# The 192 features contracted as 128 + 64 rows, with the 64-row parts of two results on the two halves of the array

## What was changed

The features are split as 128 + 64. The first 128 rows are one matmul over the whole array. The last 64 features are held twice, in partitions 0 to 63 and 64 to 127, and the 64-row parts of two neighbouring results are issued one behind the other, one from the lower half of the partitions, the other from the upper. A turn writes the 64 features to partitions 0 to 63 as a transpose, and to 64 to 127 as a matmul with the identity. In the expert stages all six up results now have a bank each, the turns share one bank where they had two, and the two down results share one bank and are copied out together.

```diff
+        def turn_rows(pe, bank, col, src):
+            pe.transpose(PS[0:D2, bank, col:col + P], src, ident[:, :])
+            return pe.matmul(PS[D2:P, bank, col:col + P], src, ident[:, :], start=True, stop=True)
+
+        def rest(a, odd):
+            return a[D2 * odd:D2 * (odd + 1)]
...
         def ln_pe(pe, n):
...
-                    last = pe.transpose(PS[0:DH, j, q * P:(q + 1) * P], XT[:, b, k * DH:(k + 1) * DH], ident[:, :])
+                    if k:
+                        last = turn_rows(pe, j, q * P, XT[:, b, P:D])
+                    else:
+                        last = pe.transpose(PS[:, j, q * P:(q + 1) * P], XT[:, b, 0:P], ident[:, :])
...
         def qkv_pe(pe, l, n):
+            def project(j, k):
+                g, qk, ch = job(j)
+                col = (1 - qk) * D + ch * DH
+                w, x = wqkv[l][:, k, col:col + DH], XN[:, k, g * G:(g + 1) * G]
+                if k:
+                    w, x = rest(w, j % 2), rest(x, j % 2)
+                return pe.matmul(PS[0:DH, j % 4, :], w, x, start=k == 0, stop=k == 1)
...
-                for k in range(DC):
-                    last = pe.matmul(PS[0:DH, j % 4, :], wqkv[l][:, k, col:col + DH], XN[:, k, g * G:(g + 1) * G],
-                                     start=k == 0, stop=k == 1)
-                last.then_inc(sem("qk_projected"), 1)
+                project(j, 0)
+                if j % 2:
+                    project(j - 1, 1).then_inc(sem("qk_projected"), 1)
+                    project(j, 1).then_inc(sem("qk_projected"), 1)
... (the V product, the router, the dense MLP's up product and the state-space input likewise, in pairs)
         def moe_pe(pe, l):
             def turn(i, x):
...
-                for k in range(DC):
-                    for r in range(2):
-                        last = pe.transpose(PS[0:DH, s, k * R + r * P:k * R + (r + 1) * P], XIN[:, s, r, k * DH:(k + 1) * DH], ident[:, :])
+                for r in range(2):
+                    pe.transpose(PS[:, 0, r * P:(r + 1) * P], XIN[:, s, r, 0:P], ident[:, :])
+                for r in range(2):
+                    last = turn_rows(pe, 0, R + r * P, XIN[:, s, r, P:D])
...
             def up(i, x):
...
                 for f in range(FC):
-                    n = 6 * x + f
-                    if not (isinstance(i, int) and 12 * i + n < 4):
-                        pe.wait_ge(sem("mlp_gelu"), 12 * i + n - 3)
-                    for k in range(DC):
-                        last = pe.matmul(PS[:, 2 + n % 4, 0:R], W1s[:, s, k, f * P:(f + 1) * P], XTT[:, s, k, :], start=k == 0, stop=k == 1)
-                    last.then_inc(sem("mlp_up"), 1)
+                    if not is0(i, x, 1):
+                        pe.wait_ge(sem("mlp_gelu"), 12 * i + 6 * (x - 1) + f + 1)
+                    pe.matmul(PS[:, 1 + f, 0:R], W1s[:, s, f * P:(f + 1) * P], XTT[:, s, 0, :], start=True, stop=False)
+                for f in range(FC):
+                    pe.matmul(PS[:, 1 + f, 0:R], w1_rest(s, f), rest(XTT[:, s, 1, :], f % 2), start=False, stop=True).then_inc(sem("mlp_up"), 1)
```

More of the change, by code:

```diff
@@ L17 @@
 DC, DH = 2, 96
+D2 = D - P
 G = 512
@@ L38 @@
 C96 = {}
-for _n in ("bq0", "bk0", "ln1_g", "ln1_b", "bq1", "bk1", "ln2_g", "ln2_b"):
+for _n in ("bq0", "bk0", "bq1", "bk1"):
     C96[_n] = 2 * len(C96)
 N96 = 2 * len(C96)
-C128 = {"b_in": 0, "conv_b": 3, "conv_w": 6, "mlp_b1": 18}
-N128 = 24
+C128 = {"b_in": 0, "conv_b": 3, "conv_w": 6, "mlp_b1": 18, "ln1_g": 24, "ln1_b": 26, "ln2_g": 28, "ln2_b": 30}
+N128 = 32
 ROW = {"bv0": 0, "bv1": D, "bo0": 2 * D, "bo1": 3 * D, "b_out": 4 * D, "mlp_b2": 5 * D, "norm_w": 6 * D, "bs": 7 * D, "gb": 7 * D + E0}
@@ L105, in build @@
         H = sb("H", [P, NB, D], F32)
-        XN = sb("XN", [DH, DC, T], F32)
+        XN = sb("XN", [P, DC, T], F32)
         c96 = sb("c96", [DH, N96], F32)
@@ L113, in build @@
         projT = sb("projT", [BASIN, D], F32)
-        wqkv = [sb(f"wqkv{l}", [DH, DC, 3 * D], F32) for l in range(2)]
+        wqkv = [sb(f"wqkv{l}", [P, DC, 3 * D], F32) for l in range(2)]
         wo = [sb(f"wo{l}", [DH, DC, D], F32) for l in range(2)]
-        wr = [sb(f"wr{l}", [DH, DC, E], F32) for l, E in enumerate((E0, E1))]
+        wr = [sb(f"wr{l}", [P, DC, E], F32) for l, E in enumerate((E0, E1))]
         b2 = [sb(f"b2{l}", [E, D], F32) for l, E in enumerate((E0, E1))]
@@ L122, in build @@
         order = sb("order", [P, E0], F32)
-        w_in = sb("w_in", [DH, DC, DI + NS], F32)
+        w_in = sb("w_in", [P, DC, DI + NS], F32)
         w_x = sb("w_x", [P, IC, 72], F32)
@@ L181, in build @@
         mark = cur[0] = max(cur[0], os_at + 8 * G)
-        W1s = at([DH, 2, DC, FF], F32, 4096)
+        W1s = at([P, 2, FF + FF // 2], F32, 4096)
         W2s = at([P, 2, FC, D], F32)
@@ L205, in build @@
         XIN = at([P, 2, 2, D], F32)
-        XTT = at([DH, 2, DC, R], F32)
+        XTT = at([P, 2, DC, R], F32)
         YB = at([P, 2, 2, D], F32)
@@ L361, in ln_act @@
                 act.wait_ge(sem("ln_turned"), j + 1)
-                dst, src = XN[:, k, g * G:(g + 1) * G], PS[0:DH, j, :]
+                dst, src = XN[:, k, g * G:(g + 1) * G], PS[:, j, :]
                 if gain is None:
@@ L365, in ln_act @@
                 else:
-                    ins = act.activation(dst, src, ACT.Identity, scale=c96[:, C96[gain] + k:C96[gain] + k + 1],
-                                         bias=c96[:, C96[bias] + k:C96[bias] + k + 1])
+                    ins = act.activation(dst, src, ACT.Identity, scale=c128[:, C128[gain] + k:C128[gain] + k + 1],
+                                         bias=c128[:, C128[bias] + k:C128[bias] + k + 1])
                 ins.then_inc(sem("ln_done"), 1)
@@ L385, in qkv_pe, with project_v @@
         def qkv_pe(pe, l, n):
+            def project(j, k):
[5 more added lines that the diff above has]
+                return pe.matmul(PS[0:DH, j % 4, :], w, x, start=k == 0, stop=k == 1)
+            def project_v(b, k):
+                x, w = XN[:, k, b * P:(b + 1) * P], wqkv[l][:, k, 2 * D:3 * D]
+                if k:
+                    x, w = rest(x, b % 2), rest(w, b % 2)
+                return pe.matmul(PS[:, 4 + b % 4, 0:D], x, w, start=k == 0, stop=k == 1)
             for j in range(NJ):
-                g, qk, ch = job(j)
-                pe.wait_ge(sem("ln_done"), max(2 * g + 2, min(j, 3) + 1))
+                pe.wait_ge(sem("ln_done"), max(2 * job(j)[0] + 2, min(j, 3) + 1))
                 if j >= 4:
                     pe.wait_ge(sem("qk_evac"), j - 3)
-                col = (1 - qk) * D + ch * DH
-                for k in range(DC):
-                    last = pe.matmul(PS[0:DH, j % 4, :], wqkv[l][:, k, col:col + DH], XN[:, k, g * G:(g + 1) * G],
-                                     start=k == 0, stop=k == 1)
-                last.then_inc(sem("qk_projected"), 1)
+                project(j, 0)
+                if j % 2:
+                    project(j - 1, 1).then_inc(sem("qk_projected"), 1)
+                    project(j, 1).then_inc(sem("qk_projected"), 1)
             for b in range(NB):
@@ L398, in qkv_pe @@
                     pe.wait_ge(sem("v_evac"), b - 3)
-                for k in range(DC):
-                    last = pe.matmul(PS[:, 4 + b % 4, 0:D], XN[:, k, b * P:(b + 1) * P], wqkv[l][:, k, 2 * D:3 * D],
-                                     start=k == 0, stop=k == 1)
-                last.then_inc(sem("v_projected"), 1)
+                project_v(b, 0)
+                if b % 2:
+                    project_v(b - 1, 1).then_inc(sem("v_projected"), 1)
+                    project_v(b, 1).then_inc(sem("v_projected"), 1)
         def qkv_dve(v, l):
@@ L758, in router_pe, with score @@
             E = (E0, E1)[l]
-            for b in range(NB):
-                pe.wait_ge(sem("ln_done"), DC * (b // 4 + 1))
-                for k in range(DC):
-                    last = pe.matmul(PS[:, 0, b * E:(b + 1) * E], XN[:, k, b * P:(b + 1) * P], wr[l][:, k, :], start=k == 0, stop=k == 1)
+            def score(b, k):
+                x, w = XN[:, k, b * P:(b + 1) * P], wr[l][:, k, :]
+                if k:
+                    x, w = rest(x, b % 2), rest(w, b % 2)
+                return pe.matmul(PS[:, b % 2, b * E:(b + 1) * E], x, w, start=k == 0, stop=k == 1)
+            for b in range(0, NB, 2):
+                pe.wait_ge(sem("ln_done"), DC * (b // 4 + 1))
+                if b == 0:
+                    pe.wait_ge(sem("ln_done"), 2)
+                score(b, 0)
+                score(b + 1, 0)
+                score(b, 1)
+                last = score(b + 1, 1)
             last.then_inc(sem("logits"), 1)
@@ L807, in router_dve @@
             o = ROW["bs"] if l == 0 else ROW["gb"]
-            c(v.tensor_tensor(lg, PS[:, 0, 0:NB * E].rearrange("p (b e) -> p b e", e=E),
-                              rows[:, o:o + E].unsqueeze(1).broadcast_to([P, NB, E]), ALU.add))
+            for odd in range(2):
```

(86 more changed lines are left out.)

## The program it belongs to

```python
qkv    = h @ in_w.T + in_b                                  # both attentions, 12 heads of 16
logits = xt @ Ws + bs                                       # router 0: 8 experts, best one
h      = gelu(einsum('td,edf->etf', xt, W1) + b1)           # expert up: 192 -> 768
y      = einsum('etf,efd->etd', h, W2) + b2                 # expert down: 768 -> 192
xz     = x @ W_in + b_in                                    # state-space block: 192 -> 384 + 8 used
x      = x + gelu(x @ mlp_w1 + mlp_b1) @ mlp_w2 + mlp_b2    # dense MLP
logits = xm @ gate_w.T + gate_b                             # router 1: 4 experts, best two
```

## Baseline

| what | value |
| --- | --- |
| time, median of 3 | 1591.34 us |
| the profiled execution: its own time, its span | 1587.82 us, 1585.8 us |
| busy: TensorE, its weight loads, VectorE, ScalarE, GpSimd | 1305.9, 720.1, 789.4, 677.3, 281.0 us |
| granted TensorE clock, mean of the span | 0.894 |
| layer-norm turns, line 376: 160 records | 29.8 us busy, mean 367 ns |
| V product, line 400: 128 records | 21.7 us busy, mean 328 ns |
| state-space input, line 1137, 64 records of 512 columns in two shapes | 21.7 and 7.5 us busy |
| ScalarE GELU of a tile's bank, line 1014 | mean 472 ns |
| GpSimd part of one Q or K result, line 452, in a stretch of six | 9.02 us for 6 |

### Its profile

The page is one execution under the profiler, slowest core; times in us unless marked ns, Lnnn a source line. Parts: engine busy times, 40 slices in busy tenths (PEclk is TensorE's granted clock), DMA queues, the critical chain, the costliest instruction groups (busy, mean ns, idle before and its releaser), DMA issues. The chain is left out here.

```text
span 1585.8 us, 24217 instructions
## 1 busy us (share of the span) xinstructions
PE 1305.9 (82%) x7808; PEld 720.1 (45%) x7808; DVE 789.4 (50%) x1746; ACT 677.3 (43%) x943; POOL 281.0 (18%) x470
## 2 busy tenths in 40 slices
PE   3859999999976999383495999999999961999960
PEld 2432333333364999330351233333345751899960
DVE  3757888888451000244775788888830141000012
ACT  3505666666722333044150666666663220444310
POOL 3540000000004000310081000110001016000026
PEclk9978999999976999787595999999999965999985
DMA  6130111111314555202022011111001013455533
GB/s 83 42 118 21 32 32 30 30 30 31 124 47 132 158 169 150 70 1 60 40 84 76 27 34 32 31 31 30 21 2 31 0 43 102 115 165 172 173 120 107
DMA packets 67756, 110.69 MB, mean 70 GB/s; under 512 B 19448, under 2 KB 41356, under 8 KB 67436
## 3 DMA queue, kind: packets, MB, share of 16 engines
q1 hardware_dynamic: 60220, 92.62, 19.9%
q0 software_dynamic: 7296, 16.66, 4.1%
q10 hardware_dynamic: 176, 0.59, 0.1%
HBM read 78.60 MB, written 30.93 MB: 69 GB/s over the span
## 5 line engine op out<-in xcount | busy, mean ns | idle before, releaser
L638 DVE TENSOR_REDUCE arena<-PS 128x1 f32<-128x512 f32 x768 | 494.0, 685 | 118.7 <-PE PS L503 112.4
L584 ACT ACTIVATE arena<-PS 128x1024 f32<-128x1024 f32 x384 | 382.6, 1026 | 133.6 <-PE PS L513 132.7
L503 PE MATMUL PS<-arena 96*128 96x512 bf16 x768 | 259.4, 403 | 36.4 <-DMA arena<-qparts 28.0
L525 PE MATMUL PS<-arena 128*32 128x256 f32 x3072 | 246.3, 393 | 0.3
L513 PE MATMUL PS<-arena 99*128 99x512 bf16 x768 | 235.5, 389 | 3.0 <-ACT arena L584 2.7
L1036 DVE COPY arena<-PS 128x192 f32<-128x192 f32 x68 | 24.3, 358 | 353.0 <-PE PS L975 353.0
L964 PE MATMUL PS<-arena 96*128 96x256 f32 x816 | 186.5, 385 | 0.2 <-ACT arena L1004 0.2
L503 PEld LDWEIGHTS PS<-arena 96*128 96x128 bf16 x768 | 75.1, 98 | 213.4 <-DVE arena L638 134.6
L964 PEld LDWEIGHTS PS<-arena 96*128 96x128 f32 x816 | 155.0, 193 | 22.2 <-issue 0.8
L975 PE MATMUL PS<-arena 128*128 128x192 f32 x816 | 137.9, 326 | 0.0
L975 PEld LDWEIGHTS PS<-arena 128*128 128x128 f32 x816 | 134.3, 190 | 1.7
(11 more groups left out here) (161 smaller groups left out, 1183.3 us busy)
## 6 DMA issues: line engine op xcount, KB each, us to landing
arena<-in_moe_w SPq DMA_DIRECT2D x68, 576.0 KB, 4.3
arena<-xsort POOLq DMA_DIRECT2D x34, 192.0 KB, 5.0
ysort<-arena SPq DMA_DIRECT2D x34, 192.0 KB, 4.1
kparts<-arena SPq DMA_DIRECT2D x24, 192.0 KB
qparts<-arena SPq DMA_DIRECT2D x24, 192.0 KB
arena<-kparts SPq DMA_DIRECT2D x48, 96.0 KB
arena<-qparts SPq DMA_DIRECT2D x48, 96.0 KB
xsort<-zrow SPq DMA_DIRECT2D x1, 3648.0 KB, 22.1
```

Source lines behind the costliest of these rows:

```text
L503: pe.matmul(PS[:, half, :], KQ[1][s][0:KA, qb * P:(qb + 1) * P], KQ[0][s][0:KA, half * 512:(half + 1) * 512], start=True, stop=True).then_ ...
L525: last = pe.matmul(PS[VW * j:VW * (j + 1), 7, 0:S // 4], VS[:, s, kb, :], PR[:, x % 8, j * (S // 4):(j + 1) * (S // 4)], start=kb == 0, st ...
L584: act.activation(PR[:, x % 8, :].rearrange("p (a b) -> p a b", a=2), PS[:, 2 + 2 * (x % 2):4 + 2 * (x % 2), :], ACT.Exp).then_inc(sem("k_t ...
L638: v.tensor_reduce(MH[:, s, qb, half:half + 1], PS[:, half, :], AX, ALU.max).then_inc(sem("max_part"), 1)
```

## A guess before measuring

TensorE was taken to bound the changing stages; experts -14, dense MLP -7, state-space input -4, Q and K -6, V and routers 0, turns +14 summed to -17 us, so about 1575 us, range 1542 to 1603.

## Measured

New time over old: 1.0487, so slower.

The kernel with the change takes 1668.07 us, the median of four runs (1665.99 to 1672.98), beside 1589.59 us for the kernel before in the same sessions: a ratio of 1.0487 with a 95% interval of 1.0464 to 1.0510. That is about 78 us slower, where 1575 us was predicted. The profiled execution took 1672.98 us, with a span of 1671.3 us and a mean granted clock of 0.871 (0.894 before).

A forecast was written before the change was run, and what follows sets the result against it.

The forecast's parts named there:

- two halves of the rows share the array: Expert up product: halves of the rows expected to behave like column strips; up 4.1 to 4.6 us, 0.6 to 1.1 less.
- the 1.8 feared for their weight loads: Expert up product: weight loads don't shrink, at 0.148 us a router record, so twelve half loads might need 1.8 us.
- 0.12 us for a change of the array's split: All changed stages: charge for each change of the array's split, from attention's eight records, 0.57 us against 0.43 ideal.
- the term for the turns of the norms and of the MLP: Five norms and MLP's turn: sixteen more matmuls and eight to 32 changes each, 1 to 5.5 us each, +14 us.
- the improbable case at 32 us: Turned blocks alternate with changes both ways, 32 us in norms; experts gain nothing: about 1606 us; slower by over 0.5%: 0.19.
- The experts: Expert tiles: up 0.6 to 1.1 us less, turns 0.2 to 0.7 more; -0.4 us a tile, -14 for 34.
- Dense MLP: Dense MLP's product of 41.8 us: less a quarter, plus 24 changes of the array's split, -7 us.
- State-space input: State-space input product: -4 us, stated without a derivation.
- Q, K and V: Attention inputs: Q and K could lose 10 of 55.4 us, GpSimd limits this to -6; V and routers 0.

## Looking back

### Why the prediction was wrong

The main cause of the slowdown is the second copy of the 64 features, made by a matmul on half of the array's columns between transposes. The six stages that turn activations for all tokens (five norms, and one ahead of the dense MLP) went from 33.5 to 107.7 us, 74 of the 85.5 us by which the span grew. With that matmul replaced by a second transpose, and nothing else altered, the kernel took 1572.13 us instead of 1668.07.

- **That two halves of the rows share the array** was right, and so was the size: the prediction put the up product of an expert tile at 4.1 to 4.6 us, and it went from 5.20 to 4.29, or 4.49 with the 0.20 that down took more behind it. Twelve half-array records take 1.50 us, not the 1.8 feared for their weight loads. That 1.8 came from the router's mean of 0.148 us a record, which mixes two clocks: at the full clock 37 of those records took 4.10 us, 0.11 each.
- **0.12 us for a change of the array's split** was worked out from the attention loop, where eight records on column strips took 0.57 us and ideal sharing would take 0.43; the difference is 0.14. For the turns the size was right. In the turn ahead of the dense MLP, at the full clock, 64 records took 11.41 us with 32 changes, 8.23 us with eight when the same instructions were grouped (in each bank all transposes first, then the matmuls), and 7.28 us with none when the matmul was made full-width, with the transpose written over its lower half: 0.13 us each. Beside the products a change cost more, 0.20 us: 1.50 us for the twelve half-array records where half of 2.60 would be 1.30, and 4.10 against 3.90 for down. The Trainium skill says in "TensorEngine Tiling (Array Packing)", under Key Properties, that changing the tiling mode drains TensorE, while going to another tile does not. The traces agree: changes cost what is said here, and the half-array records of the up product, which go from one half of the rows to the other and back, run in pairs of 0.21 us without a gap.
- **The step that failed is the term for the turns of the norms and of the MLP**: "1 to 5.5 us each, at a low clock partly: +14". The measured sum is +74 us, and this is 60 of the about 102 us between the change that was forecast (-17) and that of the span (+85.5). The prediction did name the alternation with a change both ways, but as the improbable case at 32 us and not as what the code does at every block. Even at the full clock that case was priced too low: ahead of the MLP the turns rose by 7.7 us, 4.1 for the 32 changes (11.41 - 7.28) and 3.6 for the sixteen matmuls (7.28 - 3.70), 0.22 each, where 5.5 less 32 changes of 0.12 leaves 1.7 for them. In the norms the clock came on top. In the last norm it stayed at 0.50 for all of the turns, 19.38 us, where before it had reached 1.00 after some 4 us of transposes. So a norm's 13.9 us more split into 8.0 for the clock (19.38 - 11.41), 4.1 for the changes and 3.6 for the additional work, less the 1.8 by which the norm's turns of before (5.50) already stood above the same turns at full clock (3.70).
- **The low clock comes from the gaps**, as far as the runs show it. In the last norm the clock reached 1.00 after 3.6 us of turns in the kernel before, after 3.5 with the same turns grouped, after 4.0 with the full-width matmul and after 5.4 with two transposes, and these three variants' turns took 9.95, 9.28 and 8.12 us. With the change it stayed at 0.50 through every norm but the third, where it rose after 17.3 of 18.6 us. (For the first norm the trace has no reading of the clock, but a block takes the same 0.97 us there.) But the same alternation starting at a full clock, ahead of the MLP, kept 1.00 for all of its 11.4 us. The pattern did not let the clock fall there, and it held it low in the norms. The low clock carried over into the routers, which took 5.0 us more together and lost that excess when the turns were two transposes.
- **The experts** were to gain 0.4 us a tile and lost 0.12, as the turns were sized too low here too. They took 0.83 us more (forecast 0.2 to 0.7), and the whole part of up behind them another 0.20, 2.79 us against 2.59; down took 0.20 more behind the half-array records. With two transposes the turns take 0.66 us and the tile 8.85, 0.7 less than before. Over both stages +8.2 us was measured where -14 was forecast; 4 of the 8.2 are the 34 tiles, the rest falls outside the steady run of tiles.
- **Dense MLP** -7 forecast, -5.6 measured. A quarter of 41.8 is 10.4, and the 4.8 that is missing, over 24 changes, is again 0.20 us each. **State-space input** -4 forecast, -0.7 measured: of its pairs only every other one shares the array. A pair of two 128-column results takes about 1.06 us, a pair of a 128-column and an 8-column one 2.0, as the timeline after shows (start us, us, what); no run isolates this.

```profile
738.44 1.13 PE L1179 MATMUL PS<-XN,w_in 64*128 64x512 f32 x4
739.50 2.08 PE L1174 MATMUL PS<-XN,w_in 128*128 128x512 f32 x4
741.51 2.07 PE L1179 MATMUL PS<-XN,w_in 64*128 64x512 f32 x4
```

- **Q, K and V** were to gain 6 us, all in Q and K with V put at 0, and lost 5.6. Q and K gained about 2 us in each attention (4 once the turns were two transposes). V lost 5.7 and 4.3: TensorE reaches it earlier, and then waits for VectorE to empty the banks, 6.7 us in both attentions where it was 1.8. Its mean clock was 0.80 and 0.89 where it had been 1.00. V was not tried alone, so how much of its loss is this wait and how much the changes and the clock stays open.

The kernel whose turns are two transposes took 1572 us, close to the 1575 that was forecast, but its stages do not match the forecast terms. The experts gained 20.9 us where 14 was forecast, and Q, K and V lost 5.0 where 6 was to be gained; turns (+10.2 against +14), MLP and state-space input missed by 4, 1 and 3. The errors cancel in part, and that nearness is luck.

### What to carry to other kernels

Half-array matmuls pay where they stand in runs: count the changes between whole and half array in program order, at 0.13 us each here between short turns and 0.20 beside the products, and do not put one between every two short operations. What TensorE saves ahead of a stage that waits for another engine may not show in the time, as in V here. If an operand is wanted on both halves of the partitions, overlapping transposes of features 64 to 191 and 128 to 191 make it with the array whole. Short stages that follow an idle TensorE need their own price at half clock, and a pattern with gaps can hold the stage and the one behind it there, as it did here in the norms and the routers.

### What the runs showed of the hardware

- A transpose that writes 64 partitions alternates with a full-width transpose or a full-width matmul without a gap (0.11 us and 0.22 us from start to start at the full clock); a matmul that writes only partitions 64 to 127 does not. Whether its place or its kind decides was not tried.
- Two float32 matmuls of 64 rows and 256 columns, one on each half of the rows, ran as pairs of 0.21 us, where one whole matmul record took 0.217. Twelve such records took 1.50 us, entry included.
- The price of a change at half clock: a block took 0.97 us there, and without changes its three records would take, by estimate, twice the 0.33 us of the full clock, 0.66; the rest is 0.15 to 0.16 us a change. It grows little with the slower clock.
- The granted clock rises on transposes alone: before, in the last norm, TensorE had been idle for 5.1 us and then done nothing but transposes for 3.7 us at 0.54, and the rest of them ran at 1.00. The Trainium skill says in "TensorE: Matmul & The Clock Gate", in "Part 4: PE-mode transpose", that the full clock does not engage for transpose mode; this trace does not agree, and the measurement decides.
